# Key stacks copied in rows of 2888 bytes and in awaited lots of two, with the last stack, the weight rings and the last experts in other homes

**Profiler page.** How to read it: one execution, slowest core, us unless ns; L and a number is a source line. 1 busy time by engine, 2 the same in 40 slices (tenths; PEclk the granted TensorE clock), 3 DMA queues, 4 the chain that set the end, 5 groups by cost and what they waited for, 6 DMA issues and landing times.

```text
span 560.2 us, 11829 instructions; the slowest of 8 cores (544.4 to 560.2 us)
## 1 busy us (share of the span) xinstructions
PE 484.4 (86%) x4544; PEld 328.9 (59%) x4544; DVE 318.3 (57%) x862; ACT 249.5 (45%) x645; POOL 85.3 (15%) x70
## 2 busy tenths in 40 slices
PE   2999999889989998996778797898959799997695
PEld 2988878553324776775623366677525348775552
DVE  3768757178434458771575347665636456764522
ACT  3531545216534247672123324765525443865221
POOL 0401870032000056120230000023100000000000
PEclk9999999868878888586777898999979999999699
DMA  7720032997999910000059984003994978005070
GB/s 189 219 90 4 6 99 56 310 310 83 112 319 326 315 36 2 1 2 1 0 65 114 306 276 149 3 2 44 112 241 173 350 265 310 1 2 197 30 288 29
DMA packets 17483, 76.13 MB, mean 136 GB/s; under 512 B 3904, under 2 KB 11409, under 8 KB 13076
## 3 DMA queue, kind: packets, MB, share of 16 engines
q1 hardware_dynamic: 17428, 75.38, 49.5%
HBM read 66.30 MB, written 0.20 MB: 119 GB/s over the span
## 4 chain that ended last, share of the span: by engine, by line
PE 71%; DVE 9%; issue 7%; DMA 6%; ACT 5%; DVEq 2%; ACTq 0%; SPq 0%
PE ring L664 31%; PE ring L679 13%; PE wide L791 7%; PE wide L962 6%; DMA expert_weights<-in_experts 5%; PE wide L817 3%; PE ring L986 3%; PE wide L810 2%; PE ring L962 2%; DVEq L1932 2%; DVE queries_or_hidden L1537 1%; DMA expert_weights<-in_wk 1%; PE ring L911 1%; DVE negmax L1529 1%; PE ring L741 1%
## 5 line engine op out<-in xcount | busy, mean ns | idle before, releaser
L679 PE MATMUL ring<-ident,weights 100*121 100x100 f32 x384 | 68.8, 291 | 8.0 <-ACT weights L1207 7.9
L1154 ACT ACTIVATE queries_or_hidden<-ring 128x256 f32<-128x256 f32 (+4 forms) x83 | 36.3, 441 | 82.4 <-PE ring L664 63.5
L679 PEld LDWEIGHTS ring<-ident,weights 100*121 100x121 f32 x384 | 57.3, 197 | 16.4 <-ACT weights L1207 12.1
L1537 DVE COPY queries_or_hidden<-ring 121x300 f32<-121x300 f32 x96 | 44.5, 463 | 32.5 <-PE ring L679 27.1
L1529 DVE TENSOR_REDUCE negmax<-ring 100x1 f32<-100x361 f32 x96 | 49.0, 524 | 11.5 <-PE ring L664 11.2
L1207 ACT ACTIVATE weights<-scores_kept,negmax 100x361 f32<-100x361 f32 x64 | 38.0, 594 | 36.5 <-DVE negmax L1526 32.8
L817 PE MATMUL wide<-ident 128*128 128x112 bf16 x424 | 43.2, 231 | 0.0
L1207 ACT ACTIVATE weights<-ring,negmax 100x361 f32<-100x361 f32 x64 | 35.9, 564 | 15.1 <-DVE negmax L1529 15.1
L664 PE MATMUL ring<-wide_values,queries_or_hidden 128*32 128x256 f32 x480 | 38.3, 439 | 3.0 <-issue 3.0
L1912 DVE COPY wide_values<-expert_weights 128x512 f32 x78 | 36.0, 514 | 8.0 <-issue 4.5
L791 PE MATMUL wide<-queries_or_hidden,values 121*32 121x100 f32 x576 | 37.4, 270 | 2.8 <-ACT queries_or_hidden L1154 1.4
(11 more groups left out here) (312 smaller groups left out, 939.5 us busy)
## 6 DMA issues: line engine op xcount, KB each, us to landing
expert_weights<-in_experts SPq DMA_DIRECT2D x18, 2048.0 KB, 13.5
expert_weights<-in_experts SPq DMA_DIRECT2D x8, 1536.0 KB, 18.8
keys<-key_parts SPq DMA_DIRECT2D x48, 180.5 KB, 12.1
matrices<-in_matrices SPq DMA_DIRECT2D x2, 1280.0 KB, 10.9
keys<-in_experts SPq DMA_DIRECT2D x1, 2048.0 KB, 8.3
expert_weights<-in_matrices SPq DMA_DIRECT2D x1, 1280.0 KB, 20.8
expert_weights<-in_wk SPq DMA_DIRECT2D x2, 512.0 KB, 7.5
expert_weights<-in_wv SPq DMA_DIRECT2D x2, 512.0 KB, 9.3
```

What stands on the lines that cost most here:

```text
L679: op = pe.transpose(o, i, ident[0:rows, 0:rows])
L1154: act.activation(dst, src, fn, **kw).then_inc(done.sem, done.one(name))
L1537: dve.tensor_copy(M.probsT[:, hh % 4, :], bank(M, name)[0:KP, 0:KT * S]).then_inc(done.sem, done.one(name))
```

**Starting point.**

| | us |
|---|---|
| median of 3 executions | 562.48 (554.43 to 562.51) |
| the profiled execution | 561.95 |
| its span, core 4, the slowest | 560.2 |
| the other cores' spans | 544.4 to 559.9 |
| PE busy in the span | 484.4 (86%) |
| DVE, ACT, POOL busy | 318.3, 249.5, 85.3 |
| share of the chain that ended last: PE, DVE, issue, DMA | 71%, 9%, 7%, 6% |

**Computes.**

```python
x = x + tanh(g_xattn[L]) * xattn_L(layernorm(x), ctx)
x = x + tanh(g_ffn[L]) * ffn_L(layernorm(x))
# xattn 1..3: heads of 16 dimensions
q, k, v = heads(xn @ Wq + bq), heads(ctx @ Wk + bk), heads(ctx @ Wv + bv)
out = softmax(q @ k.T / 4) @ v          # layer 1: abs() of the scores; layer 2: rope and rmsnorm on q and k
# ffn 0, 1: top 2 of 8 by a gate; ffn 2: two given experts per token, hidden 1024
# ffn 3: top 1 switch with a capacity, E = 8, D = 256, H = 1024
expert_outputs = gelu(expert_inputs @ W1[e]) @ W2[e]
```

**Change tried.**

- A copy of the key stack now takes both blocks of 128 key rows at once, so that a row of a transfer has 2888 bytes instead of 1444: 8 transfers of 361 KB for a stack in place of 16 of 180.5 KB. The stack's layout changes with it (8 x both blocks), and the scores read it by a new index.
- Transfers go out in lots of two, and SyncE waits for each lot to land before it issues the next.
- The stack of layer 1 is issued behind the load of pass 3 of the first mixture, no longer ahead of it. The stack of layer 2 stays where it was in the order.
- The stack of layer 3 goes to the buffer wide_values, and no longer waits for the last scores of the third attention (s2.31), only for its key parts.
- The third mixture's ring of up weights moves to keys, and one half of its ring of down weights to weights.
- The last mixture has seven homes. Expert 4 (in keys) and expert 5 (in the freed matrices and key_parts) are loaded at the end of the third mixture. Expert 6 has its halves loaded after the last transposed probabilities and after the last projection. Only expert 7 waits for an expert of the same mixture to be done.

```diff
@@ -38,6 +38,7 @@
 BIG = 1e30
 RING = 6
 SLOTS = 4
+HOMES = SLOTS + 3
 SLOT_WIDTH = 4096
 WEIGHTS_WIDTH = 18944
 AHEAD = 3
@@ -47,6 +48,7 @@
 Q_PART = (0, 0, 0, 1, 1, 1, 2, 2)
 K_PART = (0, 1, 2, 0, 1, 2, 0, 1)
 STACK = len(Q_PART)
+LOT = 2
 SLOTS3_WIDTH = NB * E * GROUPS * GROUP
 
 OVER = 6
@@ -284,7 +286,10 @@
 
     M.kT0 = parts_over("keys_high", 8 * NB * CE)[:, :].rearrange("p (m t) -> p m t", m=8)
     keys = sb("keys", [128, 8 * NB * CE])
-    M.kstack = keys[0:16 * STACK, 0:8 * NB * C].bitcast(BF16).rearrange("p (h t) -> p h t", h=HEADS)
+    def stack_in(home):
+
+        return home[0:16 * STACK, 0:8 * NB * C].bitcast(BF16).rearrange("p (h x) -> p h x", h=8)
+
     M.slot.append(keys[:, 0:SLOT_WIDTH])
 
     moved = parts_over("slots_and_moved", SLOTS3_WIDTH + NB * E * S + 4 * NB * D)
@@ -299,11 +304,10 @@
     M.rot, M.rot_c, M.rot_s = [
         wide_values[0:KP, i * quarter:(i + 1) * quarter].rearrange("p (t d) -> p t d", t=NB * KT) for i in range(3)]
     M.squares = M.rot_s
-    M.up_ring = wide_values[:, 0:2 * GROUPS * PIECE_UP].rearrange("p (n g k h) -> p n g k h", n=2, g=GROUPS, k=KD)
+    M.up_ring = [home[:, 0:2 * GROUPS * PIECE_UP].rearrange("p (n g k h) -> p n g k h", n=2, g=GROUPS, k=KD)
+                 for home in (wide_values, wide_values, keys)]
     dn_ring = wide_values[:, 2 * GROUPS * PIECE_UP:]
-    halves = [(dn_ring[:, 0:GROUPS * D], dn_ring[:, GROUPS * D:])] + \
-        [(dn_ring, M.wset[L % 2][:, 0:GROUPS * 2 * D]) for L in (1, 2)]
-    M.dn_ring = [[half.rearrange("p (g c d) -> p g c d", g=GROUPS, c=CHUNKS[L]) for half in halves[L]] for L in range(3)]
+    M.kstack = [None] + [stack_in(home) for home in (keys, keys, wide_values)]
     M.cos, M.sin = [wide_values[0:KP, 3 * quarter + i * KT * D:3 * quarter + (i + 1) * KT * D]
                     .rearrange("p (t d) -> p t d", t=KT) for i in range(2)]
 
@@ -314,10 +318,15 @@
     M.kT = scores[:, :].rearrange("p (m t) -> p m t", m=KD)
 
     weights = sb("weights", [128, PARTS * KD * NB * C // 2])
-    M.split_slot = M.wset[0][:, 0:KD * H_OF[3]], weights[:, 0:2 * H_OF[3]]
+    halves = [(dn_ring[:, 0:GROUPS * D], dn_ring[:, GROUPS * D:]), (dn_ring, M.wset[1][:, 0:GROUPS * 2 * D]),
+              (weights[:, 0:GROUPS * 2 * D], M.wset[0][:, 0:GROUPS * 2 * D])]
+    M.dn_ring = [[half.rearrange("p (g c d) -> p g c d", g=GROUPS, c=CHUNKS[L]) for half in halves[L]] for L in range(3)]
     M.probs = weights[0:S, 0:4 * C].rearrange("p (n t) -> p n t", n=4)
     M.penalty = weights[0:S, 4 * C:4 * C + NB * C].rearrange("p (b t) -> p b t", b=NB)
-    M.kparts = sb("key_parts", [128, PARTS, KD, NB * C], BF16)
+    parts = sb("key_parts", [128, PARTS * KD * NB * C // 2])
+    M.kparts = parts[:, :].bitcast(BF16).rearrange("p (n m t) -> p n m t", n=PARTS, m=KD)
+    width = KD * H_OF[3]
+    M.split_slot = {SLOTS + 1: (M.wset[0][:, 0:width], parts[:, 0:width]), SLOTS + 2: (M.wset[1][:, 0:width], weights[:, 0:width])}
 
     M.q_high[0] = heads_first(parts_over("queries_high_0", 8 * NT)[:, :])
     shared = sb("queries_or_hidden", [128, 2 * 8 * NT])
@@ -450,7 +459,7 @@
     M.loaded = {n: sem(f"{n}_loaded") for n in ("ctx_0", "ctx_1", "x", "wk_0", "wk_1", "wq", "wv_0", "wv_1", "wo", "cos",
                                                 "sin", "matrices_1", "matrices_2", "matrices_3")}
     M.half_loaded = [[sem(f"pass{p}_half{half}_loaded") for half in range(2)] for p in range(max(PASSES))]
-    M.slot_loaded = [sem(f"slot{n}_loaded") for n in range(SLOTS + 2)]
+    M.slot_loaded = [sem(f"slot{n}_loaded") for n in range(HOMES)]
     M.bias_loaded = sem("bias_loaded")
     M.result_ready = sem("result_ready")
     M.stored = sem("stored")
@@ -469,7 +478,7 @@
         piece = M.weights[:, start:start + PIECE[L]]
         return [part.rearrange("p (k h) -> p k h", h=D) for part in (piece[:, 0:PIECE_UP], piece[:, PIECE_UP:])]
     half = overflow_steps(L).index(quad_steps(L).index((p, q))) % 2
-    return M.up_ring[:, half, g, :, :], M.dn_ring[L][half][:, g, :, :]
+    return M.up_ring[L][:, half, g, :, :], M.dn_ring[L][half][:, g, :, :]
 
 
 def wait_quad(eng, M, L, p, q):
@@ -493,13 +502,13 @@
 
 def slot_number(e):
 
-    return e % (SLOTS + 2)
+    return e % HOMES
 
 
 def slot_of(M, e):
 
     n, width = slot_number(e), KD * H_OF[3]
-    up, down = M.split_slot if n > SLOTS else (M.slot[n][:, 0:width], M.slot[n][:, width:2 * width])
+    up, down = M.split_slot[n] if n > SLOTS else (M.slot[n][:, 0:width], M.slot[n][:, width:2 * width])
     return up.rearrange("p (k h) -> p k h", k=KD), down.rearrange("p (j d) -> p j d", d=D)
 
 
@@ -538,12 +547,14 @@
         n = slot_number(e)
         sp.dma_start(M.slot[n][:, 0:2 * KD * H_OF[3]], A["experts3"][e]).then_inc(M.slot_loaded[n], 16)
 
-    def stack_keys():
-
+    def stack_keys(L):
+
+        sp.wait_ge(M.k_parts.sem, M.k_parts.at(str(L)))
         for s in range(STACK):
-            for m in range(KD):
-                sp.dma_start(M.kstack[16 * s:16 * s + 16, 8 * m:8 * m + 8, :], M.kparts[:, K_PART[s], m, :])\
-                    .then_inc(M.k_stacked, 16)
+            sp.dma_start(M.kstack[L][16 * s:16 * s + 16, :, :], M.kparts[:, K_PART[s], :, :].rearrange("p m t -> p (m t)"))\
+                .then_inc(M.k_stacked, 16)
+            if s % LOT == LOT - 1:
+                sp.wait_ge(M.k_stacked, 16 * (STACK * (L - 1) + s + 1))
 
     def load_small(names):
         for name, shape, dt, same in small_loads():
@@ -580,8 +591,6 @@
     sp.wait_ge(M.filled.sem, M.filled.at("out0.1"))
     for half in range(2):
         load_half(0, 2, half)
-    sp.wait_ge(M.k_parts.sem, M.k_parts.at("1"))
-    stack_keys()
 
     def wait_pass(L, p):
         wait_copied(sp, M, L, p)
@@ -591,6 +600,7 @@
     wait_pass(0, 0)
     for half in range(2):
         load_half(0, 3, half)
+    stack_keys(1)
     wait_pass(0, 1)
     load("matrices_2", M.wset[0][:, :], A["matrices2"])
     wait_pass(0, 2)
@@ -603,8 +613,7 @@
     load("cos", M.cos, A["cos"])
     load("sin", M.sin, A["sin"])
 
-    sp.wait_ge(M.k_parts.sem, M.k_parts.at("2"))
-    stack_keys()
+    stack_keys(2)
     for p in range(2):
         wait_pass(1, p)
         for half in range(2):
@@ -612,9 +621,7 @@
     wait_quad(sp, M, 1, PASSES[1] - 1, QUADS - 1)
     load("matrices_3", M.wset[1][:, :], A["matrices3"])
 
-    sp.wait_ge(M.k_parts.sem, M.k_parts.at("3"))
-    sp.wait_ge(M.filled.sem, M.filled.at(f"s2.{HEADS_ALL - 1}"))
-    stack_keys()
+    stack_keys(3)
     for p in range(2):
         wait_pass(2, p)
         for half in range(2):
@@ -625,16 +632,21 @@
             load_expert(2 * (p - 2) + half)
 
     wait_quad(sp, M, 2, PASSES[2] - 1, QUADS - 1)
-    up, down = M.split_slot
-    width = KD * H_OF[3]
-    sp.dma_start(up, A["experts3"][SLOTS + 1][:, 0:width]).then_inc(M.slot_loaded[SLOTS + 1], 16)
-    sp.wait_ge(M.filled.sem, M.filled.at(f"s3.{HEADS_ALL - 1}"))
     load_expert(SLOTS)
+
+    def load_half_expert(e, half):
+        width = KD * H_OF[3]
+        sp.dma_start(M.split_slot[e][half], A["experts3"][e][:, half * width:(half + 1) * width]).then_inc(M.slot_loaded[e], 16)
+
+    for half in range(2):
+        load_half_expert(SLOTS + 1, half)
     sp.wait_ge(M.filled.sem, M.filled.at(f"t3.{HEADS_ALL - 1}"))
-    sp.dma_start(down, A["experts3"][SLOTS + 1][:, width:]).then_inc(M.slot_loaded[SLOTS + 1], 16)
-    for e in range(E - SLOTS - 2):
+    load_half_expert(SLOTS + 2, 1)
+    wait_projected(sp, M, 3, NB - 1)
+    load_half_expert(SLOTS + 2, 0)
+    for e in range(E - HOMES):
         sp.wait_ge(M.filled.sem, M.filled.at(f"dn.{e}"))
-        load_expert(e + SLOTS + 2)
+        load_expert(e + HOMES)
     sp.wait_ge(M.result_ready, NB)
     sp.dma_start(out.rearrange("b s d -> s b d"), M.x[:, :, :]).then_inc(M.stored, 16)
     sp.wait_ge(M.stored, 16)
@@ -759,7 +771,8 @@
             k = [buf[:, h // 2, b * CE:(b + 1) * CE] for buf in (M.kT0, M.kT0_low)]
             split_products(name, bank(M, name)[0:S, 0:CE], [(*q, *k)])
         else:
-            l, r = M.qstack[:, h, b * S:(b + 1) * S], M.kstack[:, h, b * C:(b + 1) * C]
+            start = (h // 8 * NB + b) * C
+            l, r = M.qstack[:, h, b * S:(b + 1) * S], M.kstack[L][:, h % 8, start:start + C]
             fill(name, [(bank(M, name)[0:S, 0:C], l, r, True, True)])
 
     def turn_probs(L, hh):
@@ -823,7 +836,7 @@
             keep_busy(BUSY_PHASE)
             for name, _ in stack_units(L, 0):
                 empty(name)
-            pe.wait_ge(M.k_stacked, 16 * STACK * KD * L)
+            pe.wait_ge(M.k_stacked, 16 * STACK * L)
         for hh in range(AHEAD):
             scores(L, hh)
         if L == 0:
@@ -1280,7 +1293,7 @@
             filled("u{}.{}.{}".format(L, *quad_steps(L)[overflow_steps(L)[d - 2]]))
         for g in COPIES_UP[L]["act"]:
             start = M.owners[L, "act"][GROUPS * (q - 2) + g] + STARTS_OF[L][p]
-            op = act.activation(M.up_ring[:, d % 2, g, :, :].rearrange("p k h -> p (k h)"),
```

(3 more changed lines are left out.)

**Estimate beforehand.** TensorE was taken to bound the kernel, busy for 86% of the span. From 562.5 us, 3 us of an issue stall and 0.2 us at the end came off: 562.5 - 3.2, about 559 us, range 551 to 565 us.

**After the run.** Change in run time: +0.8%.

The changed kernel takes 562.04 us (median of 20 executions, 558.09 to 572.34) against 558.42 us before (median of 20, 553.46 to 565.38). The ratio is 1.008, with a 95% interval of 1.0052 to 1.0107: slower by a little, where a gain of 0.6% was forecast. On another chip the same kernel came out at 1.0027 (0.9988 to 1.0066), an interval that holds 1, so the loss is small, and what wants an explanation is where a visible gain went. Slow executions, most of them with the cores of one die at a lower granted clock, are left out of all ratios and of all means over executions.

A forecast was written before the change was run, and what follows sets the result against it.

The forecast's parts named there:

- how long a lot takes: Last stack's transfers on SyncE: a lot of 722 KB takes 5 to 6.5 us, a stack 20 to 26 us.
- The key stacks themselves are waited for nowhere: Key stacks before the change: they land long before their attention, and nothing in the trace waits for them.
- The stall named issue, halved: 3 us.: TensorE's longest issue stall, 6.37 us, where 16 stack transfers have drained and 4 MB of experts start: half, 3 us, gained.
- The wait of 2.94 us in the third mixture stays.: TensorE's wait in the third mixture: unchanged, since its load is issued when an earlier pass is done, not the stacks.
- a late fetch of instructions: At the 6.37 us issue stall: instruction fetch held up behind packets; awaited lots leave fewer packets waiting.
- The rival named in the prediction: Third mixture: lots of 8 us or more, stack 32 us, loads at 415 or later, waits of some 4 us twice; about 568 us.
- The last experts: Last mixture: experts come earlier, but TensorE waited only 0.23 us for one of them; 0.2 us gained at the end.

**Why the prediction was wrong.**

**What came out.** The change was forecast to gain about 3 us, because awaited transfers would halve one stall, and was measured 0.8% slower on one chip and 0.3% on another, where the interval holds zero. (Of the time forecast, 559 us, 4 us are the starting point: the median of 3 executions was 562.5 us, that of 20 is 558.4.) The main cause is that it paid for a real gain with SyncE's time. The awaited lots took 8.2 us out of the second mixture (69.6 to 61.4 us, mean of the cores), but those of the first stack held SyncE for 45 us, so that the matrices of layer 2 were issued at 181.8 us and not at 149.4 us, and the tables cos and sin, by which GpSimd rotates the keys of layer 2, landed at 219 us. TensorE waited 3.7 to 9.9 us for the matrices and the attention of layer 1 took 74.8 us and not 69.5 us. With the tables put ahead of 8 MB of experts, and nothing else changed, the kernel took 0.9949 of the time before (0.9922 to 0.9975), where the change as it is took 1.003 to 1.008. The timed core is the slowest, and the waits for the matrices fell unevenly: cores 1, 3 and 7 waited 9.0 to 9.9 us and ended at 553.8 to 556.3 us, cores 0, 2 and 6 waited 3.7 to 4.2 us and ended at 536.7 to 542.2 us.

**The step that failed: how long a lot takes, and whose lots were looked at.** The prediction priced what waits behind the last stack's lots alone, and put what waits behind the first stack's at nothing. It put a lot of 722 KB at 5 to 6.5 us, from a lone load of 2 MB that landed in 8.3 us (a share by size would have been 2.9 us), and a stack at 20 to 26 us. A lot took 7.9 to 8.0 us, and the first lot of the first stack 18.7 us behind 3 MB of experts; a stack took 34 us, and the first one 45 us. The 8.3 us belonged to a load over 128 partitions; a stack's transfer writes 16 of them, and moved at 113 GB/s in the kernel before, with a DMA share (the mean busy share of the core's 16 DMA engines) of 1.05. The Trainium skill, SBUF — State Buffer, section "Door 1: The DMA port swizzle", says that DMA bandwidth depends on how many of 16 ports the partitions reach; sixteen partitions in a row reach four, so that an estimate by its 436 GB/s is 109 GB/s. The traces come near it, with 113 GB/s for short rows and 117 GB/s for long ones; no run varied the partitions, so that these ports are the bound isn't shown. The GB/s of the stretch in which a stack moves stood in the profile of before, and 722 KB at 113 GB/s is 6.5 us before any fixed time.

**"The key stacks themselves are waited for nowhere", so that nothing of them is on the path.** True of the stacks before the change, and the wrong question: SyncE's program is a line, and an await in it delays all that stands behind it. The prediction asked this of the last stack alone. Of the first it priced neither the matrices nor the tables. What stands behind an await is read from SyncE's timeline, and for each load there who needs it first: here TensorE at 181 us for the matrices, and GpSimd, which in the kernel before began to rotate at 202 us, for the tables.

**How the late tables became a stall.** This is the timeline of VectorE and of GpSimd in the changed kernel, core 4:

```profile
226.56 3.42 POOL L2215 TENSOR_TENSOR wide_values<-wide_values 121x1536 f32<-121x1536 f32 x1
230.06 2.78 POOL L2217 TENSOR_TENSOR wide_values<-wide_values 121x1536 f32<-121x1536 f32 x1
```

```profile
226.89 3.14 DVE L1874 TENSOR_TENSOR pair_compared<-pair_pick_given,pair_both_given 100x32 f32<-100x32 f32 x1
230.07 0.17 DVE L1875 TENSOR_SCALAR pair_at_given<-pair_owner_given 100x12 int32<-100x12 f32 x1
230.15 0.18 DVE L1877 TENSOR_REDUCE pair_slot_given<-pair_compared 100x4 f32<-100x32 f32 x1
230.36 0.53 DVE L1542 TENSOR_REDUCE negmax<-ring 100x1 f32<-100x361 f32 x1
```

A product of 100 x 32, part of VectorE's routing of the pairs for the next mixture, takes 3143 ns here and 180 ns in the kernel before (the row below, core 4); it ends as GpSimd's operation of 3.42 us ends. On other cores it is other operations of the same routing, on core 0 one of 3.27 us.

```profile
233.03 0.18 DVE L1861 TENSOR_TENSOR pair_compared<-pair_pick_given,pair_both_given 100x32 f32<-100x32 f32 x1
```

The row maxima of the scores (negmax) come late behind it, ScalarE waits 7.02 us for them, and TensorE for ScalarE:

```profile
232.03 0.93 PE L691 MATMUL ring<-ident,weights 100*121 100x100 f32 x3 [3.91 <-ACT weights L1220]
...
238.62 0.93 PE L691 MATMUL ring<-ident,weights 100*121 100x100 f32 x3 [5.17 <-ACT weights L1220]
```

In the kernel before, the rotation began at 201.59 us and its sums were done at 219.8 us, ahead of TensorE's count of these pairs at 229.4 us, from which VectorE's products follow. The Trainium skill, SBUF — State Buffer, section "SBUF: two separate sides", says that VectorE's operations with two SBUF inputs and GpSimd's that read SBUF take a shared port pair by an exclusive lock, for a whole instruction. The trace agrees: 3.14 us for an operation of 0.18 us, up to the end of GpSimd's. With the tables moved ahead it took 180 ns again, and no core's TensorE stood still for more than 2.4 us in that attention.

The overlap of the two engines also explains the cores of the kernels in which less was awaited. In the kernel before, the rotation ended 3.2 us after the routing had begun on cores 0, 2 and 6, and TensorE stalled 3.7 us there; with the first stack alone not awaited it ended 7.8 to 11.4 us after it on the cores 0, 1, 2, 3, 5 and 7, with stalls of 7.4 to 10.4 us, and 1.5 to 2.3 us after it on cores 4 and 6, with stalls of 2.5 and 2.9 us. So the 8 MB of experts ahead of the tables make them late, and the awaits made them later.

**"The stall named issue, halved: 3 us."** Right in sign and too small. On core 4 TensorE lost 2.90, 2.35, 3.00 and 6.37 us to issue in the three mixtures before, 14.6 us in all, and none of these stalls over 0.8 us was left after. The longest, 6.37 us from 408.0 to 414.4 us, was read as coming where the stack had just drained; the queues still moved 100 to 150 GB/s, the pace of the stack, until about 412.7 us. The prediction priced the last alone, and halved it. A stall may have cost more than itself: in the 26 us while the second stack moved, core 4's TensorE was granted a clock of 0.74 before and 0.87 after. It isn't so on every core: the eight had 0.74 to 0.99 before, 0.87 in the mean, and 0.87 to 1.00 after, 0.91 in the mean, and core 2 fell from 0.98 to 0.87. The stretch of core 4 after, 288 to 314 us (granted clock, DMA share, GB/s at the end):

```profile
288.00:314.00 26.00, 24.45 (x316) 10.73 (x316) 18.36 (x55) 11.69 (x25) 0.15 (x1) 0.87 0.67 88
```

In the kernel before, the same columns read 0.74, 1.05 and 113 from 286 to 312 us. With only its second stack awaited the kernel before gained 0.9% (0.9907, 0.986 to 0.9954).

The prediction took the stalls for a late fetch of instructions, a guess that, it said, no row shows. The trace does show the landings: its list of DMA queues has 37 packets of 0.61 MB in all in a queue named instruction, 16 KB each. In the kernel before every one of the 26 stalls of over 2.2 us named issue in the first three mixtures, on all eight cores, ended 1.3 to 2.1 us after such a packet had landed. In the third mixture of core 4 before, from 388 to 410 us, while the stack filled the queues, no such packet came (first row, the only queue listed), and from 410.5 to 412.5 us, within the stall, one did (second row). In the changed kernel three came from 388 to 411 us (third row), and TensorE didn't stall:

```profile
q1 hardware_dynamic: 1992, 2.56, 109.3%
q8 instruction: 1, 0.02, 5.3%
q8 instruction: 3, 0.05, 1.0%
```

On the mean of the cores the 25th of the packets landed 17.4 us after the start of the third mixture before and 8.2 us after it in the changed kernel. With only the second stack awaited it was still 17.0 us there, but the 18th came 28.1 us into the second mixture and not 36.8 us. So the fetch comes late where stack transfers fill the queues unawaited (DMA share 1.05) and in time where they are awaited (0.67 to 0.69). When TensorE asked for a packet no row shows. The Trainium skill, Runtime: NRT & Kernel Launch, section "Instruction fetch mechanics", says that a sequencer fetches its instructions in blocks through a DMA queue of its own; the packets of 16 KB in a queue apart from the transfers agree with it.

**"The wait of 2.94 us in the third mixture stays."** It grew. The reason given for it, that the load waited for is issued when an earlier pass is done and not when the stacks are, didn't hold: SyncE issued it at 410.2 us, when the last lot of the last stack had landed. Before, the stall of 6.37 us had also given the experts' loads time; with the stall gone, TensorE reached pass 2 sooner, and the load wasn't there: 7.49 and 2.50 us. Before, issue and waits for experts made 10.1 us in that mixture (6.37, 0.75 and 2.94), after 10.0 us. With the last stack alone not awaited they made 6.4 us, and the stage was one microsecond shorter. The rival named in the prediction, lots of 8 us that delay the third mixture's loads, had the lot right. It put the loads at 415 us or later, and they were issued at 410.2 us; and the larger share of the cost lay with the first stack, which it didn't name.

**The last experts: "0.2 us".** The wait of 0.23 us went, as forecast: TensorE waited for no expert in the last mixture after. The stage took 33.2 us after 32.9 us: the two waits of 0.67 and 1.03 us at its end are for VectorE, as before. The new homes bought no more than that.

**What stays open.** No kernel was run with both repairs, the first stack not awaited and the tables ahead of the experts, so that the loss is explained by its parts and not by their sum. With the first stack alone not awaited the kernel came to 0.9996 (0.9959 to 1.0033); the stalls of 7 to 10 us in the attention of layer 1 stayed on six cores and issue stalls of 2.5 to 4.7 us came back in the first mixture, so that this run mixes a gain with two costs. With no stack awaited the rotation still began up to some 5 us later, against the attention's first score, than before the change; whether the order of the first stack, the homes or the rows do that wasn't tried.

**What to carry to other kernels.**

An awaited transfer costs the queue that issues it, not only the engine that needs it: before awaits go in, list every load behind them in the issuing engine's program with the time at which it is first needed, and move the small urgent ones ahead of large ones that can wait. Take the time of a transfer from a stretch in which transfers of the same shape moved (here 113 GB/s into 16 partitions), not from a load of another shape. When a stall of TensorE disappears, ask what it had given time to: loads tuned to the old pace turn into the next wait, and a helper engine that comes later can meet VectorE in a place where it never met it before.

**What the runs showed of the hardware.**

- While stack transfers and loads filled the DMA queues, TensorE stood still for 2.4 to 6.4 us at a time with no wait that the profile names, and went on 1.3 to 2.1 us after a 16 KB packet of the instruction queue had landed; with the stacks in awaited lots of 722 KB the packets came 6 to 9 us sooner and the stalls were gone.
- Rows of 2888 bytes in place of 1444 moved a copy from SBUF to 16 partitions of SBUF at 117 GB/s and not 113 on one core, and at 118 to 123 and not 112 to 115 GB/s over the first 26 us of the stack on all eight.
- A VectorE operation of 180 ns with two SBUF inputs took 3143 ns beside a GpSimd operation of 3.42 us.
